# Bias products after the last pair, eight slots for rows and tiles, and six shared pairs at the end of the pair sequence

### What does this kernel compute?

```python
s = softmax(xt @ gate_w + gate_b)                  # 16 experts
idx = top 4 experts (within 4 of 8 groups, by s + bias)
w_full[t, idx] = 2.5 * s[t, idx]                   # zero elsewhere
up = silu(einsum('td,edh->teh', xt, Wu) + bu)
gt = einsum('td,edh->teh', xt, Wg) + bg
y = einsum('teh,ehd->td', up * gt * w_full[:, :, None], Wd) + w_full @ bd
y = y + (silu(xt @ sWu + sbu) * (xt @ sWg + sbg)) @ sWd + sbd   # the shared expert
return h + y
```

### Which lines change?

The weighted down biases leave the shared pairs: no transposition of `wkeep`, no copy to `wt` and no bias product there. Behind the last pair TensorE turns the weights four tiles at a time and multiplies them by the biases into banks that are free by then, and VectorE adds the product to each tile in a fourth addition. The row slots go from 6 to 8, the tile slots from 4 to 8. The last six of the 20 shared pairs go behind the 84 expert pairs. GpSimd waits for the row scatters and the `xd` stores before it clears the larger tile buffer.

```diff
@@ -74,7 +74,7 @@
 NTOK = TURNS * TILES * P
 YTRASH = NTOK * TOPK
 YROWS = YTRASH + GROUPS * 2 * E * P
-SLOTS_X, SLOTS_Y, SLOTS_T = 6, 4, 4
+SLOTS_X, SLOTS_Y, SLOTS_T = 8, 4, 8
 
 
 WA_H, WA_L, WB, WD_H, WD_L, WCOLS = 0, 256, 512, 768, 960, 1152
@@ -97,8 +97,11 @@
 
 
 ORDER = order()
-SEQUENCE = [("shared", g, i) if kind == 0 else ("expert", g, i)
-            for g in range(GROUPS) for kind, n in ((0, TPG // 2), (1, PAIRS)) for i in range(n)]
+
+SHARED_LAST = 6
+SEQUENCE = [(kind, g, i) for g in range(GROUPS)
+            for kind, i0, i1 in (("shared", 0, TPG // 2 - SHARED_LAST), ("expert", 0, PAIRS), ("shared", TPG // 2 - SHARED_LAST, TPG // 2))
+            for i in range(i0, i1)]
 NPAIR = len(SEQUENCE)
 
 LOADS = [sum(1 if SEQUENCE[p][0] == "shared" else 2 for p in range(q % SLOTS_X, q + 1, SLOTS_X)) for q in range(NPAIR)]
@@ -107,6 +110,9 @@
 
 FIRST_SUM = TPG // 2 + PAIRS + 6
 EARLY_SUMS = (GROUPS - 1) * TPG
+
+BT = 4
+assert GROUPS == 1
 
 INIT_ROWS = 6
 
@@ -275,7 +281,7 @@
         hl_h, hl_l = sb("hl_h", [P, 2, 4 * P], F32R), sb("hl_l", [P, 2, 4 * P], F32R)
 
         wb2 = sb("wb2", [DB + 2, ES, 2 * HID], F32R)
-        wt = sb("wt", [ES, 2, 2 * P])
+        wt = sb("wt", [ES, 2, BT * P])
         glu, act_t = sb("glu", [P, 2, 2, HID]), sb("act_t", [P, 2, 2, HID])
         a_h, a_l = sb("a_h", [P, 2, 2 * P], F32R), sb("a_l", [P, 2, 2 * P], F32R)
         ysb = sb("ysb", [P, SLOTS_Y, 2, D])
...
@@ -776,6 +782,10 @@
             pool.wait_ge(S["aout_done"], TILES * TURNS)
             pool.wait_ge(S["x2n_act"], 3 * TURNS)
             pool.wait_ge(S["x2n_dve"], 2 * TURNS)
+            for turn in range(TURNS):
+                pool.wait_ge(S[f"xd_out{turn}"], 16)
+            for k in range(2 * GROUPS):
+                pool.wait_ge(S[f"scattered{k}"], 16 * TPG * TOPK // 2)
             pool.memset(yt[:, :, :, :], 0.0).then_inc(S["yt_clear"], 1)
 
             def scatter(q):
@@ -935,8 +945,6 @@
             def act_high(q):
                 act.wait_ge(S["at_done"], q + 1)
                 at(act, "dn_done", 2 * (q - 1))
-                if SEQUENCE[q][0] == "shared":
-                    copy(wt[:, q % 2, :], AT_[q % 2][0:ES, 2 * P:4 * P], "wt_ready")
                 copy(a_h[:, q % 2, :], AT_[q % 2][:, 0:2 * P], "ah_ready")
 
             def weigh(q):
@@ -974,7 +982,18 @@
                 k = q - FIRST_SUM - 1
                 if 0 <= k < EARLY_SUMS:
                     store_tile(k)
+            def token_weights(n):
+                if n >= TURNS * TILES // BT:
+                    return
+                act.wait_ge(S["wkeepT_done"], n + 1)
+                at(act, "bias_done", 2 * (n - 1))
+                copy(wt[:, n % 2, :], AT_[n % 2][0:ES, :], "wkeepT_ready")
+
+            token_weights(0)
+            token_weights(1)
             for k in range(EARLY_SUMS, TURNS * TILES):
+                if k % BT == 0:
+                    token_weights(k // BT + 2)
                 store_tile(k)
 
         @block.vector
@@ -1333,7 +1352,10 @@
                 rows, o = yt[:, k % SLOTS_T, :, :], ot[:, k % SLOTS_T, :]
                 own.link(v.tensor_tensor(rows[:, 0:2, :], rows[:, 0:2, :], rows[:, 2:4, :], ALU.add))
                 own.link(v.tensor_tensor(o, rows[:, 0, :], rows[:, 1, :], ALU.add))
-                v.tensor_tensor(o, o, h2[:, k, :], ALU.add).then_inc(S["sum_ready"], 1)
+                own.link(v.tensor_tensor(o, o, h2[:, k, :], ALU.add))
+                dve.wait_ge(S["bias_done"], 2 * (k // BT) + k % BT // 2 + 1)
+                b = bank[(k // 2) % 6]
+                v.tensor_tensor(o, o, b[:, k % 2 * D:(k % 2 + 1) * D], ALU.add).then_inc(S["sum_ready"], 1)
 
             split_low(0)
             for q in range(NPAIR + 2):
@@ -1597,22 +1619,15 @@
                 at(pe, "al_ready", q - 1)
                 for j in range(2):
                     ins = tr(AT_[q % 2][:, j * P:(j + 1) * P], act_t[:, q % 2, j, :])
-                kind, g, i = SEQUENCE[q]
-                if kind == "shared":
-                    for j in range(2):
-                        ins = tr(AT_[q % 2][0:ES, (2 + j) * P:(3 + j) * P], wkeep[:, g * TPG + 2 * i + j, :])
                 ins.then_inc(S["at_done"], 1)
 
             def down(q, w, w2):
-                shared = SEQUENCE[q][0] == "shared"
                 pe.wait_ge(S["ah_ready"], q + 1)
                 pe.wait_ge(S["al_ready"], q + 1)
                 for j, name in enumerate(("y0_ready", "y1_ready")):
                     at(pe, name, q)
                     o, c = Y[j][:, 0:D], slice(j * P, (j + 1) * P)
-                    if shared:
-                        mm(o, wt[:, q % 2, c], bdn[0:ES, :], start=True, stop=False)
-                    mm(o, a_h[:, q % 2, c], w[j](WD_H, WD_L), start=not shared, stop=False)
+                    mm(o, a_h[:, q % 2, c], w[j](WD_H, WD_L), start=True, stop=False)
                     mm(o, a_l[:, q % 2, c], w[j](WD_H, WD_L), start=False, stop=False)
                     mm(o, a_h[:, q % 2, c], w[j](WD_L, WCOLS), start=False, stop=True).then_inc(S["dn_done"], 1)
 
@@ -1628,6 +1643,27 @@
                     turn_act(q - 1)
                 if q >= 2:
                     down(q - 2, *regs.pop(q - 2))
+
+            def turn_weights(n):
+                if n >= TURNS * TILES // BT:
+                    return
+                at(pe, "wkeepT_ready", n - 1)
+                for t in range(BT):
+                    ins = tr(AT_[n % 2][0:ES, t * P:(t + 1) * P], wkeep[:, n * BT + t, :])
+                ins.then_inc(S["wkeepT_done"], 1)
+
+            turn_weights(0)
+            pe.wait_ge(S["y0_ready"], NPAIR)
+            pe.wait_ge(S["y1_ready"], NPAIR)
+            for n in range(TURNS * TILES // BT):
+                turn_weights(n + 1)
+                pe.wait_ge(S["wkeepT_ready"], n + 1)
+                at(pe, "sum_ready", BT * (n - 2))
+                for t in range(BT):
+                    k = n * BT + t
+                    ins = mm(bank[(k // 2) % 6][:, k % 2 * D:(k % 2 + 1) * D], wt[:, n % 2, t * P:(t + 1) * P], bdn[0:ES, :], start=True, stop=True)
+                    if t % 2:
+                        ins.then_inc(S["bias_done"], 1)
 
 
 _ORDER = ["patches", "tokens", "conv_w", "conv_b", "wq", "wk", "wv", "wo", "tok_const", "params", "post_w",
```

More of the change, by code:

```diff
@@ L302, in early_fusion @@
             nmr_ready xn_act xn_dve xT_done xT_act xT_dve y_done y_act y_dve ascore_done nbias_ready prob_ready pimg_ready
-            pT_done pT_act pT_dve z_done z_act z_dve aout_done h2_ready nmr2_ready x2n_act x2n_dve dup_ready bug_ready bug_out wb_in wb_experts_in wt_ready xd_out0 xd_out1 xd_out2 xd_out3 xd_out4
+            pT_done pT_act pT_dve z_done z_act z_dve aout_done h2_ready nmr2_ready x2n_act x2n_dve dup_ready bug_ready bug_out wb_in wb_experts_in wkeepT_done wkeepT_ready bias_done xd_out0 xd_out1 xd_out2 xd_out3 xd_out4
             xd_out5 xd_out6 xd_out7
@@ L306, in early_fusion @@
             scattered0 scattered1 scattered2 scattered3 cnt_done table_ready
-            xr_in0 xr_in1 xr_in2 xr_in3 xr_in4 xr_in5 xt_done high_ready low_ready lowB_ready ug_done sl_ready act_ready at_done ah_ready al_ready dn_done y0_ready y1_ready
-            yidx_ready y_out0 y_out1 y_out2 y_out3 yt_clear yt_in0 yt_in1 yt_in2 yt_in3 sum_ready
-            out_stored0 out_stored1 out_stored2 out_stored3""".split()
+            xr_in0 xr_in1 xr_in2 xr_in3 xr_in4 xr_in5 xr_in6 xr_in7 xt_done high_ready low_ready lowB_ready ug_done sl_ready act_ready at_done ah_ready al_ready dn_done y0_ready y1_ready
+            yidx_ready y_out0 y_out1 y_out2 y_out3 yt_clear yt_in0 yt_in1 yt_in2 yt_in3 yt_in4 yt_in5 yt_in6 yt_in7 sum_ready
+            out_stored0 out_stored1 out_stored2 out_stored3 out_stored4 out_stored5 out_stored6 out_stored7""".split()
         S = {n: sem(n) for n in names}
```

### What does the profiler show before the change?

One profiled execution on the slowest core, in us unless ns is written; L12 is line 12 of the kernel. 1 busy time (PEld: TensorE's weight loads), 2 busy tenths in 40 slices (PEclk: granted clock), 3 DMA queues, 4 the chain that ended last, 5 costly groups with the idle time before them and its releaser, 6 DMA issues.

```text
span 873.7 us, 17818 instructions
## 1 busy us (share of the span) xinstructions
PE 677.6 (78%) x4616; PEld 587.2 (67%) x4616; DVE 563.1 (64%) x2223; ACT 334.7 (38%) x824; POOL 461.5 (53%) x696
## 2 busy tenths in 40 slices
PE   3768998898989898968559999998888988980000
PEld 3556877696968686847448888888888888970000
DVE  2744576767677777664475556777777777774655
ACT  0306351444444444322123344555555555550000
POOL 7784999471727172717577101666666666661000
PEclk8959997889899989886669999999999999995555
DMA  5300000343434331313577223555555555546785
GB/s 161 106 2 19 19 31 1 136 144 100 139 111 147 108 125 52 117 44 116 145 207 255 71 62 95 162 174 164 164 167 157 175 164 164 167 126 205 239 262 179
DMA packets 71274, 113.22 MB, mean 130 GB/s; under 512 B 12208, under 2 KB 55128, under 8 KB 70904
## 3 DMA queue, kind: packets, MB, share of 16 engines
q1 hardware_dynamic: 48842, 67.60, 26.2%
q0 software_dynamic: 16768, 40.72, 13.3%
q10 hardware_dynamic: 5568, 3.76, 1.4%
HBM read 61.78 MB, written 51.65 MB: 130 GB/s over the span
## 4 chain that ended last, share of the span: by engine, by line
PE 51%; DMA 15%; DVE 14%; SPq 7%; issue 7%; ACT 4%; DVEq 1%; POOL 0%; POOLq 0%; ACTq 0%
PE bank L1358 10%; DMA xr<-xs 7%; DMA yt<-ytok 6%; SPq L671 3%; PE bank L1418 3%; PE bank L1400 3%; PE bank L1496 3%; PE bank L1497 2%; PE bank L1461 2%; PE bank L1614 2%; PE bank L1462 2%; SPq L674 2%; PE bank L1436 2%; PE bank L1615 2%; PE bank L1592 2%
## 5 line engine op out<-in xcount | busy, mean ns | idle before, releaser
L789 POOL DMA_INDIRECT ytok<-ysb,yidx x168 | 161.1, 959 | 147.3 <-DVE yidx L1322 110.4
L769 POOL DMA_INDIRECT xs<-rowbuf,slot_i x160 | 157.4, 984 | 149.5 <-DVE slot_i L1231 102.4
L1293 DVE TENSOR_TENSOR hl_l<-bank,hl_h 128x256 fp32r<-128x256 f32 x208 | 77.6, 415 | 51.6 <-ACT hl_h L800 47.5
L800 ACT CAST hl_h<-bank 128x512 fp32r<-128x512 f32 x104 | 61.0, 587 | 92.3 <-PE bank L1358 90.8
L1358 PE MATMUL bank<-ident,xr 128*128 128x128 f32 x416 | 66.3, 283 | 23.6 <-DMA xr<-xs 23.3
L1586 PE MATMUL bank<-wx,hl_h 128*128 (+1 forms) x208 | 67.7, 326 | 0.0
L1615 PE MATMUL bank<-wx,a_h 128*128 (+1 forms) x208 | 66.5, 320 | 0.4 <-ACT ysb L953 0.2
L1358 PEld LDWEIGHTS bank<-ident,xr 128*128 128x128 f32 x416 | 45.2, 143 | 31.2 <-DMA xr<-xs 30.5
L932 ACT ACTIVATE glu<-bank 128x256 f32<-128x256 f32 x104 | 39.9, 384 | 67.2 <-PE bank L1592 66.0
L1590 PE MATMUL bank<-wx,hl_l 128*128 (+1 forms) x208 | 58.8, 283 | 3.3 <-DVE hl_l L1293 3.3
L1299 DVE TENSOR_TENSOR act_t<-bank,glu 128x256 f32<-128x256 f32 x104 | 44.1, 424 | 26.6 <-ACT glu L932 25.4
(11 more groups left out here) (382 smaller groups left out, 1905.7 us busy)
## 6 DMA issues: line engine op xcount, KB each, us to landing
xr<-xs SPq DMA_DIRECT2D x168, 144.0 KB
yt<-ytok SPq DMA_DIRECT2D x32, 384.0 KB
xd<-rowbuf SPq DMA_DIRECT2D x8, 640.0 KB, 3.6
xr<-xd SPq DMA_DIRECT2D x20, 256.0 KB
patch_sb<-in_patches_dram SPq DMA_DIRECT2D x8, 384.0 KB, 4.3
out_dram<-ot ACTq DMA_DIRECT2D x32, 96.0 KB
ytok<-ysb,yidx POOLq DMA_INDIRECT x168
xs<-rowbuf,slot_i POOLq DMA_INDIRECT x160
```

Source lines behind the costliest of these rows:

```text
L769: pool.indirect_dma_start(out=xs[turn // GT], in_=rowbuf[turn % 2][:, t, :], in_offset=None, out_offset=bass.IndirectOffsetOnAxis(ap=slot_ ...
L789: pool.indirect_dma_start(out=ytok, in_=ysb[:, n % SLOTS_Y, j, :], in_offset=None, out_offset=bass.IndirectOffsetOnAxis(ap=yidx[:, n % SLO ...
L800: nc.scalar.copy(dst, src).then_inc(S[name], 1)
L1293: v.tensor_tensor(hl_l[rows, q % 2, cols], XT[q % 2][rows, cols], hl_h[rows, q % 2, cols].bitcast(F32), ALU.subtract)\
```

### How fast was the old version?

| what | number |
|---|---|
| time, median of 3 runs | 878.48 us (877.9 to 886.39) |
| the profiled execution's own time | 875.53 us |
| its span | 873.7 us |
| mean granted TensorE clock | 0.869 of full speed |
| TensorE busy | 677.6 us, 78% |
| VectorE busy | 563.1 us, 64% |
| GpSimd busy | 461.5 us, 53% |
| scatter `ytok<-ysb,yidx` on GpSimd | 168, mean 959 ns |
| wait of that scatter for nothing else, 540 to 780 us | 31.0 us over 101 times |
| `ot<-ot,h`, one add of 128x192 on VectorE | 0.36 us, the next after 0.40 us |
| last scatter of an expert pair issued | 790.38 us |
| first add of a tile | 795.79 us, after 9.56 us of idle time |
| last row scatter `xs<-rowbuf` starts | 479.3 us |

### What was expected?

The prediction took TensorE to bound the pairs before the change, and VectorE and its loads the summing. Its terms, 32 + 29 + 9 + 5 - 2, gave 73 us off 878.5: 805 us, range 788 to 830.

### What happened to the run time?

Faster: a run takes 8.8% less time than it did.

The changed kernel takes 804.74 us (median of 4 runs, 799.9 to 811.08), the kernel before in the same comparison 882.43 us. The ratio is 0.9124, with a 95% interval of 0.9028 to 0.9219. All runs used here were undisturbed but one of the kernel before (886.03 us, in the comparison with 7 slots and with 8 slots alone), which ran in a slower state and is left out of its median there, 877.9 us.

What follows compares the result with a forecast made beforehand.

Steps and rivals of the forecast that it cites:

- the row slots: Expert pairs: two more slots end the loads' wait for a scaled pair, 2.92 to 2.57 us a pair, 29 us off.
- GpSimd as the next limit: Expert pairs: once the load wait goes, GpSimd's two scatters bound at 2.53 us a pair, taken as 2.57 with contention.
- The bias: Shared pairs: without two weight transposes and two bias products each, twenty pairs save 1.62 us apiece, 32 us off.
- The six late pairs: Before the tail: six shared pairs behind the experts cover the scatters' end and first tile loads, about 9 us off.
- The price of fewer pairs ahead of the row scatters: Start of the experts: fourteen shared pairs instead of twenty hide the row scatters, so experts may wait about 2 us.
- The tail: Summing of 40 tiles: eight slots remove most waits, a fourth add costs about 0.39 us a tile; 70 instead of 75 us.

### Why was the prediction right?

The prediction was 805 us, 73 us off a median of 878.5; measured were 804.7 us, 78 off the 882.4 us of the kernel before in the same comparison. The mechanisms held but for the next limit of the expert pairs. That the time agrees to 0.3 us is luck: off 882.4 us the same sum gives 809.

**The main cause is the row slots**, the largest of four parts. The prediction said that an expert pair's load waits until the pair six before it has been scaled, which holds the pairs at 2.92 us, and that two more slots end this wait, worth 29 us. With 6 slots again and all else as changed the kernel took 840.9 us, 36 us more, and the expert loads 3.02 us a pair instead of 2.62. Eight slots alone in the kernel before took off 31 us. The loop from one load over the work that frees a slot to the next load, read from the chain of waits with 6 slots, is 9.3 us, and about three pairs share it: 3.1 us each. With a seventh slot four pairs share it, 2.3 us, which is less than the 2.50 us that TensorE needs. The kernel with 7 slots took 803.2 us, no more than the one with 8, so the eighth brings nothing measurable. Over the last 80 of the 84 expert pairs, whose steps hold no bias product of a shared pair any more, the rows took 240.2 us before and 210.9 in the changed kernel: 29.3 us, the size of the term. But both paces in it were too low, 2.92 us from a sample of 60 us where the stage ran at 3.00, and 2.57 where it came to 2.64, and these errors cancel by luck. Taking the slots back costs more than 29 us because with 6 slots the faster shared pairs wait for rows too: the 14 ahead of the experts took 50.2 us instead of 44.7.

Landing is the longest single step of that loop, 3.01 and 2.46 us in this chain; the work of the engines up to the freed slot is some 4.1 us, SyncE's reading and issuing 2.1. The Trainium skill, "DMA: Bandwidth & Descriptors", section "Anatomy of one DMA — SWDGE (gpsimd) path", gives about 2.0 us fixed plus the bytes over 436 GB/s for GpSimd's path. For one of these loads (128 rows of 1152 bytes) that is an estimate of 2.3 us; the loads here are issued by SyncE, and the chain shows 0.1 to 0.7 us more.

**GpSimd as the next limit** was not borne out. The prediction let its two scatters of 2.53 us a pair bound the experts at 2.57, and a pair's loads took 2.62. Three paces lie side by side there. TensorE needs 2.50 us a pair and was busy 214.88 of 221 us. GpSimd's busy 152.41 us leave out the 0.30 us between two scatters; with these it needs the 2.53 us of the prediction. And SyncE, which the prediction does not name, needs 2.48 us to read the table and issue a pair's two loads: with 8 slots it waited for a freed slot for only 2.3 us in 9 times, with 6 slots for 32.0 us in 44. TensorE's waits in the changed kernel's expert stage were for rows alone, 5.9 us in 8 times. So what is left above 2.50 us points to the loads and not to GpSimd, but no run separates the three.

**The bias** was put at 32 us for the shared pairs. A shared pair did go from 4.12 to 2.50 us, but that term was 6 us too high: three early pairs lost 6.3 us, 4.3 of them waiting for rows, whose loads stand in SyncE's queue behind other copies. With the products back in the shared pairs, the pairs took 26 us more and the tail 5.7 us less, and the kernel 824.7 us. So moving the bias brings 20 us net, since the fourth addition takes a part back in the tail; its 40 steps of 0.39 us are 16 us of work, of which 5.7 showed.

**The six late pairs** were put at 9 us, for covering the end of the scatters and the first tile loads. With all shared pairs first again the kernel took 815.8 us, 11 more, and VectorE stood for 9.47 us before the first tile. The price of fewer pairs ahead of the row scatters, put at 2 us, did not show: the first expert load went out at 482.55 us, and the rows went on being turned every 2.5 us.

**The tail** was put at 5 us off, by 70 us instead of 75. It went from 73.5 to 64.7 us over 39 tiles, 8.8 off: VectorE had no wait for tile loads left. With 4 tile slots it took 77.1 us and the kernel 817.9. The term was too small by 4 us, because the prediction kept some waits in reserve for the higher rate of loads, and there were none.

Cut by stretches, the two profiled executions differ by 26.5 us in the shared pairs up to their last bias product (32 were forecast), 29.3 in the expert pairs (29, less the 2 that were not paid), 10.4 up to the first tile (9) and 8.8 in the tiles (5), 75 of 75.6 us in all. The errors of size nearly cancelled.

### What carries over to other kernels?

A ring of buffers has a turn-round time: landing, the work up to the last read, the release, and the issue of the next load. Divide it by the pairs that fit into the lead and compare that with the pace of the busiest engine, and of the queue that issues the loads; where it is longer, one more slot may bring more than a removed product, and where it is shorter, a further slot brings nothing. Work without a dependency on the slow writes belongs behind them, to cover their end, and work moved off a full engine has to be counted again where it lands.

### What did the runs show of the hardware that was not expected?

The tail loads and stores ran at 254 GB/s with a DMA share of 0.78 and let VectorE wait for nothing, while before 234 GB/s at 0.74 came with waits of 18.8 us in 10 times for tile loads (28.4 with the one before the first tile). With 4 tile slots in the changed kernel such waits were 11.1 us in 8 times. So the share did not tell that the slots, and not the DMA engines, were the limit.

TensorE's granted clock fell to 0.54 in the tail, close to the lower of its two levels, with TensorE busy for 34.79 of 70 us; before, with no work there, it was 0.50. The bias products ran far enough ahead all the same: of the 40 additions VectorE waited for the first alone, 0.5 us.

The stretch up to the first pair, in which no kernel here differs by its work, ended between 441.6 and 448.6 us in eight profiled executions; a difference of that size between two spans says nothing of a change, and the stretches have to be compared one by one.
